# Graph attention with layer norm: fp32 scores in row tiles, bursts of four head groups, and an order written out per engine

**Profile.** The page is one execution under the profiler, slowest core; times in us unless marked ns, Lnnn a source line. Parts: engine busy times, 40 slices in busy tenths (PEclk is TensorE's granted clock), DMA queues, the critical chain, the costliest instruction groups (busy, mean ns, idle before and its releaser), DMA issues.

```text
span 122.4 us, 2296 instructions; the slowest of 8 cores (114.6 to 122.4 us)
## 1 busy us (share of the span) xinstructions
PE 99.4 (81%) x676; PEld 80.0 (65%) x676; DVE 77.0 (63%) x309; ACT 71.2 (58%) x252; POOL 51.2 (42%) x66
## 2 busy tenths in 40 slices
PE   6949995059953992999999999999999999977720
PEld 6717883057942761987877878877888878846610
DVE  0437464011660222639959399999898997999981
ACT  4357432000910531598898797878898899965200
POOL 2000000000000000698792859599988849840540
PEclk9995999756999589779999999999999999999999
DMA  4899899999999999999003902999979310010013
GB/s 100 205 308 289 201 143 148 142 283 151 158 158 157 162 159 268 417 301 158 9 0 100 150 7 71 166 201 155 220 155 188 87 64 5 0 67 0 0 64 129
DMA packets 11788, 17.58 MB, mean 144 GB/s; under 512 B 1280, under 2 KB 7936, under 8 KB 11776
## 3 DMA queue, kind: packets, MB, share of 16 engines
q1 hardware_dynamic: 11776, 17.44, 69.4%
HBM read 6.42 MB, written 1.57 MB: 65 GB/s over the span
## 4 chain that ended last, share of the span: by engine, by line
PE 47%; DMA 28%; DVE 9%; SPq 5%; ACT 5%; issue 3%; POOL 1%; POOLq 0%; DVEq 0%
DMA k_stack<-k_lo 23%; PE ps_proj L335 9%; PE ps_proj L336 8%; PE ps_proj L337 7%; PE ps_probsT L398 7%; PE ps_scores L387 7%; PE ps_o L415 5%; DMA neg_scores<-x_turned 5%; SPq L215 4%; ACT probs L524 3%; PE ps_proj L424 2%; DVE k_lo L616 2%; ACT k_hi L511 1%; DVE weight_rows L658 1%; DVE neg_scores L631 1%
## 5 line engine op out<-in xcount | busy, mean ns | idle before, releaser
L524 ACT ACTIVATE probs<-neg_scores,neg_max 128x128 f32<-128x128 f32 x96 | 37.2, 391 | 8.5 <-DVE neg_max L631 8.5
L284 POOL TENSOR_TENSOR folded<-neg_scores 128x768 f32<-128x768 f32 (+1 forms) x8 | 14.1, 1760 | 55.5 <-DVE neg_max L631 55.5
L631 DVE CUSTOM_DVE_ANT_0 neg_scores<-ps_scores,adj_sb 128x128 f32<-128x128 f32 x96 | 21.9, 283 | 12.2 <-PE ps_scores L387 12.2
L387 PE MATMUL ps_scores<-k_stack,q_stack 96*128 96x128 f32 x96 | 16.0, 293 | 12.2 <-DMA k_stack<-k_lo 12.2
L387 PEld LDWEIGHTS ps_scores<-k_stack,q_stack 96*128 96x128 f32 x96 | 13.1, 200 | 13.4 <-DMA k_stack<-k_lo 13.4
L524 ACT ACTIVATION_READ_ACCUMULATOR probs<-neg_scores,neg_max 128x1 f32 x96 | 18.2, 190 | 0.0
L533 ACT ACTIVATE probsT<-ps_probsT 128x512 f32<-128x512 f32 x24 | 14.1, 586 | 4.3 <-PE ps_probsT L398 4.3
L398 PE MATMUL ps_probsT<-ident,probs 128*128 128x128 f32 x96 | 15.6, 285 | 1.2 <-ACT probs L524 1.2
L335 PE MATMUL ps_proj<-xT_hi,w_hi 128*128 128x512 f32 x33 | 15.1, 458 | 0.0
L336 PE MATMUL ps_proj<-xT_hi,w_lo 128*128 128x512 f32 x33 | 14.5, 441 | 0.0
L337 PE MATMUL ps_proj<-xT_lo,w_hi 128*128 128x512 f32 x33 | 14.2, 430 | 0.0
(11 more groups left out here) (77 smaller groups left out, 186.3 us busy)
## 6 DMA issues: line engine op xcount, KB each, us to landing
q_stack<-q_hi SPq DMA_DIRECT2D x6, 256.0 KB, 13.9
k_stack<-k_hi SPq DMA_DIRECT2D x6, 256.0 KB, 14.1
xb<-x_rows SPq DMA_DIRECT2D x2, 768.0 KB, 18.2
q_stack<-q_hi SPq DMA_DIRECT2D x12, 128.0 KB, 3.7
k_stack<-k_hi SPq DMA_DIRECT2D x12, 128.0 KB, 4.2
out<-rows SPq DMA_DIRECT2D x7, 192.0 KB, 2.0
neg_scores<-x_turned SPq DMA_DIRECT2D x3, 256.0 KB, 5.7
neg_scores<-w_qk SPq DMA_DIRECT2D x4, 192.0 KB, 5.9
```

The costliest lines, as they stand in the source:

```text
L284: pool.tensor_tensor(half[:, heads], neg_scores[n][:, heads, 0:N // 2], neg_scores[n][:, heads, N // 2:N], ALU.add).then_inc(halved, 1)
L387: mm = pe.matmul(ps_scores[s % 2][:, j * N:(j + 1) * N], q_stack[:, t, j, g * N:(g + 1) * N], k_stack[:, t, j, g * N:(g + 1) * N], start=T ...
L524: ex = act.activation(probs[:, s % 2, j, :], neg_scores[n][:, h, :], ACT.Exp, bias=neg_max[n][:, h:h + 1], scale=-1.0, accum_out=prob_sum[ ...
L631: op = dve.tensor_tensor_reduce(neg_scores[n][:, h, :], ps_scores[s % 2][:, j * N:(j + 1) * N], adj_sb[:, G, :], -2.0, NEG_INIT, ALU.add, ...
```

**Timings so far.**

| what | value |
|---|---|
| median of 3 runs | 125.53 us (124.17 to 126.27) |
| the profiled execution: time, span of its slowest core | 124.17 us, 122.4 us |
| spans of the 8 cores | 114.6 to 122.4 us |
| TensorE matmul busy | 99.4 us (81%) |
| VectorE, ScalarE, GpSimd busy | 77.0, 71.2, 51.2 us |
| share of TensorE, DMA, VectorE in the chain that ended last | 47%, 28%, 9% |
| k_stack transfers in that chain | 23% |
| SBUF and HBM traffic of the DMA engines | 17.58 MB, of which 6.42 MB read from HBM |

**Computes.**

```python
def ref(x, adj, Wq, Wk, Wv, bv, Wo, bo):        # x: 64 graphs x 128 nodes x 384; 12 heads of 32
    q = (x @ Wq.T).reshape(b, n, 12, 32)
    k = (x @ Wk.T).reshape(b, n, 12, 32)
    v = (x @ Wv.T + bv).reshape(b, n, 12, 32)
    bias = (adj + adj)[:, None]
    scores = jnp.einsum('bqhd,bkhd->bhqk', q, k) * 384 ** -0.5 + bias
    row_nonzero = jnp.any(scores != 0, axis=-1, keepdims=True)
    scores = jnp.where(row_nonzero, scores, -jnp.inf)
    p = jnp.nan_to_num(softmax(scores))
    out = jnp.einsum('bhqk,bkhd->bqhd', p, v).reshape(b, n, 384)
    return layernorm(x + out @ Wo.T + bo)       # no scale or shift, eps 1e-5
```

**Modification.** q and k stay in SBUF as fp32 (one copy each out of PSUM, q on ScalarE, k on VectorE), and a head's scores are one fp32 matmul over its 32 rows, in the row tile of that head, into the head's own PSUM bank. The work goes in six bursts of four cells (a cell is one head group of one graph): three bursts over the first four graphs, then the second four. A burst's scores are issued together and wait for the biases of the whole burst before. Head weights (inverse sums, zero for empty rows) are turned per cell by four matmuls in column tiles. The first projections of q and k go by slices of the contraction, into four banks side by side. The order of each engine is written out.

```diff
-    k_stack = sb("k_stack", [PARTS * D, CK, RG, TOK], FP32R)
+    q_sb = sb("q_sb", [P, QUADS, CK, TOK])
+    k_sb = sb("k_sb", [P, QUADS, CK, TOK])
+    cells = [(g, t) for t in range(CK) for g in range(QUAD)] + [(QUAD + g, 0) for g in range(QUAD)]
+    cells += [(4, 1), (5, 1), (4, 2), (5, 2), (6, 1), (6, 2), (7, 1), (7, 2)]
...
-            def scores(s):
-                pe.wait_ge(stacked[t][0 if Q == 0 else 1 + g // PAIR], STACKED)
-                if s >= 2:
-                    pe.wait_ge(biased, s - 1)
-                for j in range(RG):
-                    mm = pe.matmul(ps_scores[s % 2][:, j * N:(j + 1) * N], q_stack[:, t, j, g * N:(g + 1) * N],
-                                   k_stack[:, t, j, g * N:(g + 1) * N], start=True, stop=True)
+            def scores(b):
+                if b:
+                    pe.wait_ge(biased, BURST * b)
+                for i, (G, t) in enumerate(cells[BURST * b:BURST * (b + 1)]):
+                    pe.wait_ge(q_done, qk_count(G // QUAD, t))
+                    pe.wait_ge(k_done, qk_count(G // QUAD, t))
+                    for j in range(RG):
+                        d = slice(j * D, (j + 1) * D)
+                        mm = pe.matmul(ps_scores[j][:, i * N:(i + 1) * N], q_sb[d, G // QUAD, t, tokens(G)],
+                                       k_sb[d, G // QUAD, t, tokens(G)], start=True, stop=True,
+                                       tile_position=(j * D, 0))
                 mm.then_inc(scores_ready, 1)
...
+            def turn_cell_weights(bank, i):
+                for j in range(RG):
+                    head = weight[:, i * RG + j:i * RG + j + 1].to_broadcast([P, D])
+                    mm = pe.matmul(bank[j * D:(j + 1) * D, i * N:(i + 1) * N], head, ident[:, :], start=True, stop=True,
+                                   tile_position=(0, j * D))
+                return mm
...
+            def project_first():
+                outs = [("q", 0, 0), ("k", 0, 0), ("q", 0, 1), ("k", 0, 1)]
+                for c in range(CK - 1):
+                    pe.wait_ge(x_high, c + 1)
+                    pe.wait_ge(w_high, c + 1)
+                    for stage in outs:
+                        part(stage, c, w_hi, xT_hi, c == 0, False)
...
+            warm_up(FIRST_WARM)
+            project_first()
             scores(0)
+            project_q(0, 2)
+            project_k(0, 2)
+            turn_probs(0)
+            scores(1)
+            project_v(0)
+            turn_probs(1)
...
+            def keep_q(Q, t):
+                act.wait_ge(q_ready, qk_count(Q, t))
+                act.activation(q_sb[:, Q, t, :], bank_of(("q", Q, t))[:, :], ACT.Copy, scale=HALF_SCALE)\
+                    .then_inc(q_done, 1)
...
+            def keep_k(Q, t):
+                dve.wait_ge(k_ready, qk_count(Q, t))
+                dve.tensor_copy(k_sb[:, Q, t, :], bank_of(("k", Q, t))[:, :]).then_inc(k_done, 1)
```

More of the change, by code:

```diff
@@ L53, in graph_attention_layernorm @@
     RG = P // D
-    STEPS = GRAPHS * CK
+    CELLS = GRAPHS * CK
+    BURSTS = CELLS // BURST
+    SLOTS = BURST * RG
     HALF_SCALE = 0.5 * float(C) ** -0.5
@@ L150, in graph_attention_layernorm @@
         x1_loaded = sem("x1_loaded")
-        stacked = [[sem(f"stacked{t}_{k}") for k in range(3)] for t in range(CK)]
-        stored = [sem(f"stored{n}") for n in range(2)]
+        stored = [sem(f"stored{n}") for n in range(Z)]
         zeros_set, consts_set = sem("zeros_set"), sem("consts_set")
@@ L202, in _ @@
[L202 to L228, removed]
@@ L236, in restack @@
[L236 to L250, removed]
@@ L251, in _, with store @@
-            restack(2, 1)
-            for G in range(2, GRAPHS):
+            def store(G):
+                sp.wait_ge(*(normed, G + 1) if G < GRAPHS - 2 else (last_normed, G - GRAPHS + 3))
+                sp.dma_start(out[G], z_sb[:, G % Z, :]).then_inc(stored[G % Z], DMA)
+            for c in range(CK):
+                load_x0(c)
+                load_first(c)
+            sp.dma_start(w_third_raw, w_third).then_inc(w_third_loaded, DMA)
+            load_adj(0)
+            sp.dma_start(wv_raw, w_v).then_inc(wv_loaded, DMA)
@@ L253, in _ @@
+            sp.dma_start(bv_row[:, :], bv.to_broadcast([P, C])).then_inc(bv_loaded, DMA)
+            sp.dma_start(x1_raw[:, :, :], x_turned[1].rearrange("c p n -> p c n")).then_inc(x1_loaded, DMA)
+            sp.dma_start(wo_raw, w_o).then_inc(wo_loaded, DMA)
+            load_adj(1)
+            sp.dma_start(bo_row[:, :], bo.to_broadcast([P, C])).then_inc(bo_loaded, DMA)
+            load_xb(0)
+            load_xb(1)
+            for G in range(GRAPHS):
                 store(G)
-            for n in range(2):
-                sp.wait_ge(stored[n], DMA * GRAPHS // 2)
+            for n in range(Z):
+                sp.wait_ge(stored[n], DMA * len(range(n, GRAPHS, Z)))
@@ new lines, in split_x1, with low_heads @@
+            def split_x1():
+                for c in range(CK):
+                    pool.wait_ge(x1_high, c + 1)
+                    pool.tensor_tensor(xT_lo[:, 1, c, :], x1_raw[:, c, :], xT_hi[:, 1, c, :].bitcast(FP32),
+                                       ALU.subtract).then_inc(x1_split, 1)
+            def low_heads(b):
+                pool.wait_ge(o_high, b + 1)
+                pool.tensor_tensor(weighted_heads(xT_lo, b), as_weighted(oT[:, :], b),
+                                   weighted_heads(xT_hi, b).bitcast(FP32), ALU.subtract).then_inc(o_split, 1)
@@ new lines, in _ @@
+            fold_scores(0)
+            split_x1()
+            fold_scores(1)
+            low_heads(0)
+            pool.wait_ge(wo_high, 1)
+            pool.tensor_tensor(w_lo[:, 3, :, :], wo_raw, w_hi[:, 3, :, :].bitcast(FP32), ALU.subtract)\
+                .then_inc(wo_split, 1)
+            fold_scores(2)
+            for G in range(4):
+                add_bo(G)
+            low_heads(1)
+            fold_scores(3)
+            for G in range(4, 8):
+                add_bo(G)
+            low_heads(2)
@@ L328, in _, with warm_up @@
+            fold_scores(4)
+            fold_scores(5)
+            normalise(0)
+            low_heads(3)
+            normalise(1)
+            low_heads(4)
+            normalise(2)
+            normalise(3)
+            normalise(4)
+            normalise(5)
+            normalise(6)
+            normalise(7)
         @block.tensor
         def _(pe):
+            def warm_up(times):
+                for _ in range(times):
+                    pe.matmul(ps_scores[0][:, 0:N], zeros[:, :], zeros[:, :], start=True, stop=True)
@@ new lines, in project_first, with part @@
+            def project_first():
+                outs = [("q", 0, 0), ("k", 0, 0), ("q", 0, 1), ("k", 0, 1)]
+                def part(stage, c, w, x, start, stop):
+                    n, col = (0 if stage[0] == "q" else 1), slice(stage[2] * P, (stage[2] + 1) * P)
+                    return pe.matmul(bank_of(stage)[:, :], w[:, n, c, col], x[:, 0, c, :], start=start, stop=stop)
+                for c in range(CK - 1):
[3 more added lines that the diff above has]
+                        part(stage, c, w_hi, xT_hi, c == 0, False)
+                    pe.wait_ge(x_split, c + 1)
+                    for stage in outs:
+                        part(stage, c, w_hi, xT_lo, False, False)
+                    pe.wait_ge(w_split, c + 1)
+                    for stage in outs:
+                        part(stage, c, w_lo, xT_hi, False, False)
+                    if c == 0:
+                        warm_up(SECOND_WARM)
+                pe.wait_ge(x_high, CK)
+                pe.wait_ge(w_high, CK)
+                for stage in outs:
+                    part(stage, CK - 1, w_hi, xT_hi, False, False)
+                    pe.wait_ge(x_split, CK)
+                    part(stage, CK - 1, w_hi, xT_lo, False, False)
+                    pe.wait_ge(w_split, CK)
+                    part(stage, CK - 1, w_lo, xT_hi, False, True).then_inc(q_ready if stage[0] == "q" else k_ready, 1)
@@ L418, in probs_times_v, with burst_times_v @@
                 mm.then_inc(pv_done, 1)
-            def turn_weights(G):
-                bank = take_bank(("turn", G))
-                pe.wait_ge(weight_done, G + 1)
-                for c in range(CK):
-                    mm = pe.transpose(bank[:, c * N:(c + 1) * N], weight_rows[:, c * P:(c + 1) * P], ident[:, :])
+            def burst_times_v(b):
+                pe.wait_ge(v_done, QUAD if b < CK else GRAPHS)
+                pe.wait_ge(pT_done, BURST * (b + 1))
+                if b:
+                    pe.wait_ge(o_done, b)
+                for s in range(BURST * b, BURST * (b + 1)):
+                    probs_times_v(ps_o, s)
@@ new lines, in turn_cell_weights, with turn_weights @@
+            def turn_cell_weights(bank, i):
[4 more added lines that the diff above has]
+                return mm
+            def turn_weights(b):
+                bank = take_bank(("turn", b))
+                pe.wait_ge(weight_done, b + 1)
```

(307 more changed lines are left out.)

651 lines of the change are left out of this document (217 added, 434 removed).

**Predicted.** TensorE was taken to bound the kernel where fed, but scores waited for SBUF copies. The terms summed to 125.5 - 13.9 = 111.6 us, the forward count to 108; the forecast was 109 us, range 101 to 117.

**After the run.** New time over old: 0.808, so faster.

The changed kernel takes 100.8 us (median of 12 runs; nine lie between 100.6 and 101.0 us, three between 108.5 and 108.9), against 129.3 us for the kernel before (median of 14 runs, 123.9 to 132.1 us). The ratio is 0.808, 95% interval 0.803 to 0.814; it leaves out runs in which one die is slower than the other or which lie over 1.5% above the fastest of the same kernel. It is not 100.8 / 129.3: it puts the kernel before at some 124.7 us (100.8 / 0.808), so that the gain is 24 us by the ratio and 28.5 us by the medians.

The account below looks back on a forecast made before the run.

Parts of the forecast that it names:

- TensorE's idle and half-clock time from 20 to 50 us: Scores waiting for SBUF copies that stack q and k: copies, low halves and waits go, -14.7 us for that stretch.
- later copies and unevenness between cores: The reload's later wait, and this core's 6 us over the median of its die (117.3 us): put at -6 us.
- The work of small tiles: Tiled matmuls on TensorE at 0.35 us a cell: scores -2.9 us, weights turned cell by cell +4.7 us.
- The waits between bursts: One set of score banks: later bursts wait for biases, about 3.4 us of VectorE, mostly covered by projections; +5 us.
- The start: First four projections, at the kernel's beginning: expected to end near 19 us.
- The forward count of the prediction: Whole kernel: projections to 19 us, 76 us TensorE work, 5 waits, 6 closing chain, 1.8 between span and time: 108 us.
- closing chain: Work behind the last matmul, expected to stay: 6 us.
- The rival: Score row tiles run one behind another (+14 us), later bursts wait 3.4 us in full: near 135 us; chance of slower 0.03.

**Why the prediction was right, and where its sum was off.**

**The main cause.** The forecast was a clear gain, from 125.5 to 109 us (range 101 to 117), because the scores would stop waiting for DMA copies that stack q and k by rows. That is what happened: the changed kernel took 100.8 us, a little under the lower end of the range (the measured ratio of 0.808 makes 101.4 of the 125.5 us), and none of TensorE's waits in it is for a DMA, where 12.2 us were on the slowest core before. Taking the copies out of the old kernel, with its order and its count of matmuls kept, brought it from 130.6 to 111.1 us, most of the way. Putting copies of the old shape into the new kernel took it from 100.8 to 129.4 us, with TensorE idle for 23.7 us in two waits. That is twice the waits of the kernel before, so it does not measure them; it shows that nothing else in the new kernel hides such copies. The waits for the copies are therefore the main cause, shown from both sides. How many of the microseconds are theirs is known only as a range.

**The size of that term fits the forecast in part by luck.** I had counted 14.7 us for TensorE's idle and half-clock time from 20 to 50 us and 6 us for later copies and unevenness between cores: 20.7 us. With the copies taken out, the old kernel lost 19.5 us against its time in the same set of runs (130.6 us), but 14.4 us against the 125.5 us from which I had started, and 13.8 us between the spans of the slowest cores. In one execution of the kernel before, waits for the copies of 5.3 to 12.2 us by core go with spans of 114.6 to 122.4 us; that the same makes one set of its runs slower than another is likely and not shown. The part for unevenness was read as 6 us from a row that gives 5.1 (122.4 less 117.3). After the change all eight cores of the profiled run lie within 0.6 us of each other (98.3 to 98.9 us), and within 2.8 us in its other runs at 100.6 to 101.0 us.

**The work of small tiles was mis-sized.** The prediction took the pace of tiled matmuls from steps of the kernel before in which each tiled piece stood alone between full-array matmuls (0.35 us a cell for probabilities times v) and said the same for scores and weights. Two lines beside those shown ahead of the prediction give the 0.35 us (91.62 to 91.97) and the 0.46 us of a turning of weights (92.86 to 93.32):

```profile
91.97 0.66 PE L398 MATMUL ps_probsT<-ident,probs 128*128 128x128 f32 x4
...
93.32 0.42 PE L415 MATMUL ps_o<-probsT,v_sb 128*32 128x128 f32 x8
```

In bursts they run faster: scores 0.275 us a cell, probabilities times v 0.22, weights 0.25. From the rows, over 24 cells: scores -4.7 us (forecast -2.9), probabilities times v -3.1 (forecast 0), weights 6.0 us in place of 3.7, +2.3 (forecast +4.7). Net -5.5 where +1.8 was forecast. For probabilities times v the grouping does it: with the same matmuls, but the cells issued one by one between other work, a cell went back to 0.36 us, the full-array matmul behind it lost another 0.10 us, and the kernel took 106.4 us. In the same run a cell of scores by itself took 0.43 us. The weights were not taken apart. The Trainium skill, "TensorEngine Tiling (Array Packing)", section "Key Properties", says that changing the tiling mode drains TensorE. The 0.14 us that a lone cell loses would fit that, but no run here separates it from what any short group of matmuls costs: behind four full-array transposes, where no tiling changes, the next matmul also takes 0.31 us in place of 0.23.

**The waits between bursts did not come.** With one set of score banks I charged 5 us for bursts that wait until the four cells before them are biased. TensorE's list of waits after the change has no such entry; projections stand between the bursts in its timeline. What it has is 2.1 us for ScalarE's copies of turned probabilities near 32 us, and the granted clock is 0.83 in the stretch from 30 to 40 us.

**The start was not credited.** The prediction put the end of the first four projections near 19 us; they end at 15.5. With the projections done one after another, everything else unchanged, the first scores of the slowest core came at 19.2 us and the kernel took 104.6 us (median of four runs, 103.4 to 105.2). So the slices are worth some 3 to 4 us of the time. The work of all four outputs on an early slice fills the time until the next one lands; without it TensorE of the slowest core waited 2.2 us by 10.4 us and then ran matmuls at half pace until 14.2 us. On another core of that run the first scores came 1.6 us later than in the changed kernel and the span was the same, 98.9 us, with the granted clock at 1.00 and not 0.83 from 30 to 40 us. So an early start does not by itself shorten the span by as much.

**The sum with measured terms.** From the old kernel without its copies: 111.1 - 5.5 (tiled work) - 3.8 (start, by the medians) = 101.8 us, against 100.8. One microsecond is open, and the terms come from different kernels. The forward count of the prediction, 19 + 76 + 5 + 6 + 1.8 = 108 us, reads in the trace: first scores at 15.5 us, 77.4 us from there to the end of the last matmul's turn (waits included, where 81 were forecast), 6.0 us of closing chain, 1.8 us between span and time, 100.7 us. That 77.4 lies so near 81 is partly luck. The tiled work took 19.7 us where 25.2 were counted (24 cells at 3 x 0.35) and the waits 2.8 where 5 were, which would leave 73 us; some 4 us of work were priced too low. Among them are the first full-array matmul behind each of 21 groups of short ones (0.08 to 0.10 us each) and the stretch at lowered clock (1.3 us).

**The rival did not happen.** Row tiles running one behind another would have cost 0.94 us a cell; they took 0.275 us in a burst, faster than one 96-row matmul per head at 0.47 us, and 0.43 us by themselves.

**What stays open.** The copies' share is 14 to 19.5 us, depending on which set of runs of the kernel before it is taken from. With quicker copies put back (3 to 4 us to land) the new kernel took 111.3 us: TensorE waited 7.7 us and the time grew by 10.5, so a microsecond of waiting cost more than a microsecond, part of it by the half clock behind the waits. And of the 5.6 us lost when the cells were issued one by one, some 1 us is accounted for neither by the cost of lone cells nor by idle time.

**What to carry to other kernels.**

Before a data layout is built by copies on the chip, look at what the consumer does until they land: here the layout saved matmul passes and cost 14 to 19.5 us, since too little other work was ready meanwhile and TensorE came back at half clock. Issue tiled matmuls of one shape together, and price them from a row where they stand together. When operands arrive in slices, work through all outputs slice by slice, so that the last slice finds little work left; here that was worth 3 to 4 us of 104.6. Before a gain is called measured, look how far the kernel that it is measured from moves: here by 8 us (123.9 to 132.1).

**What the hardware showed that was not expected.**

The shape of a copy's destination halves its rate. In the run with copies from 128 rows to 128 rows the DMA engines moved 312 GB/s from 20 to 30 us at a busy share of 0.87; with the same sources, three of four copies going to 32 rows by four heads, 178 GB/s at a share of 1.04, and a 256 KB copy landed 13 to 17 us after its issue, the wait behind copies issued before it included, and not 3 to 4. Both stretches hold a load of 768 KB from HBM besides. The size of the pieces is not the reason: both runs send 144 packets per copy (2592 for 18 copies, 3456 for 24, counted over those of the changed kernel). The Trainium skill, "SBUF — State Buffer", section "Door 1: The DMA port swizzle", says that DMA bandwidth depends on how many of the 16 SBUF ports the partitions reach, that partitions 0 to 31 reach eight, and gives 189 GB/s for them, measured with 1 MiB. The 178 GB/s here is near that; the ports themselves are not in the trace. The rate of the kernel before in its copying stretch, 158 to 222 GB/s, is of the same kind, with loads from HBM among the copies.

A wait also costs clock, though not each one. In the run with copies of the old shape the granted clock was 0.50 (1.2 GHz of 2.4) in the stretch in which TensorE stood still and 0.69 in the next, where it was busy for 8.7 of 10 us. In the run with the projections one after another TensorE of the slowest core had three short waits for slices of the weights, 2.2 us in all by 10.4 us, and from 11 to 14 us matmuls of 512 columns started 0.43 us apart, against 0.23 us later. Another core of the same run had two such waits, 2.2 us in all, and kept a granted clock of 1.00 from 10 to 15 us, with starts 0.23 us apart from 11.6 us on.
